# A gather held until an earlier one has landed, in a batched matmul with gathered matrices

## The diff under test

The gather of T[1]'s second pair waits until T[0]'s second pair has landed; T[2] and T[3], issued behind it by the same engine, follow. The load of x[1]'s second pair no longer waits for that gather but goes out behind the gather of T[1]'s first pair, as the first pair of x[1] does. x[2] and x[3] still wait for the gather of T[2].

```diff
             sp.dma_start(x_in[1][:, :PAIR], x_by_pair[1][0])._wait_ge(gathers_begun, T1_PAIR0).then_inc(x_pair_loaded[1][0], 16)
-            sp.dma_start(x_in[1][:, PAIR:], x_by_pair[1][1])._wait_ge(gathers_begun, T1_PAIR1).then_inc(x_pair_loaded[1][1], 16)
+            sp.dma_start(x_in[1][:, PAIR:], x_by_pair[1][1])._wait_ge(gathers_begun, T1_PAIR0).then_inc(x_pair_loaded[1][1], 16)
             sp.dma_start(x_in[2][:], x_by_partition[2])._wait_ge(gathers_begun, T2_WHOLE).then_inc(x_loaded[2], 16)
 ...
             for b, h in ((0, 1), (1, 0), (1, 1)):
+                if (b, h) == (1, 1):
+                    pool.wait_ge(t_pair_loaded[0][1], 16)
                 pool.indirect_dma_start(
                     t_in[b][:, h * PAIR:(h + 1) * PAIR].rearrange("p c n -> p (c n)"), None, table_by_pair,
                     bass.IndirectOffsetOnAxis(ap=pair_index[:, b, h:h + 1], axis=0),
                     engine_sem=gathers_begun).then_inc(t_pair_loaded[b][h], 16)
```

## What the kernel has to compute

```python
# x: (32, 512, 512) f32, fwd_steps: (32,) int in 1..98, T: (100, 512, 512) f32
Tb = T[fwd_steps - 1]
return x + jnp.einsum('bij,bjk->bik', Tb, x)
```

## Where the time went without the edit

| | us |
|---|---|
| median of three runs | 65.64 (61.55 to 67.14) |
| the profiled execution's own time | 60.94 |
| span of its slowest core (core 1) | 59.1 |
| spans of all cores | 57.2 to 59.1 |
| busy in the slowest core: TensorE | 52.8 (89%) |
| VectorE | 30.5 (52%) |
| ScalarE | 18.2 (31%) |
| GpSimd | 7.8 (13%) |
| median from issue to landing, x by pairs (4) | 11.8 |
| the same, T by pairs (3) | 12.0 |
| the same, x[2] and x[3] | 19.6 |
| share of the chain of waits: TensorE | 56% |
| the same: the load of x | 20% |

### Profiler output for the unedited kernel

The page is one execution under the profiler, slowest core; times in us unless marked ns, Lnnn a source line. Parts: engine busy times, 40 slices in busy tenths (PEclk is TensorE's granted clock), DMA queues, the critical chain, the costliest instruction groups (busy, mean ns, idle before and its releaser), DMA issues.

```text
span 59.1 us, 601 instructions; the slowest of 8 cores (57.2 to 59.1 us)
## 1 busy us (share of the span) xinstructions
PE 52.8 (89%) x216; PEld 39.7 (67%) x216; DVE 30.5 (52%) x49; ACT 18.2 (31%) x27; POOL 7.8 (13%) x14
## 2 busy tenths in 40 slices
PE   0999993999999974999999999999999999999910
PEld 0543430888688832888888888888888888889900
DVE  1040009690170009899919999999907940404220
ACT  0900074900610067850079909970000000000000
POOL 3007888881000000000000000000000000000000
PEclk9999999999999999999999999999999999999999
DMA  0236993959799999999999995069000059840422
GB/s 0 10 14 241 377 363 97 155 97 169 139 202 324 363 410 416 338 327 299 355 333 344 410 383 227 6 266 421 22 0 0 0 238 383 266 177 11 175 92 89
DMA packets 3042, 12.62 MB, mean 213 GB/s; under 512 B 480, under 2 KB 736, under 8 KB 2144
## 3 DMA queue, kind: packets, MB, share of 16 engines
q1 hardware_dynamic: 2016, 8.26, 39.2%
q0 software_dynamic: 880, 4.19, 26.6%
q10 hardware_dynamic: 144, 0.13, 0.6%
HBM read 8.39 MB, written 4.19 MB: 213 GB/s over the span
## 4 chain that ended last, share of the span: by engine, by line
PE 56%; DMA 20%; issue 12%; DVE 3%; SPq 2%; ACT 2%
DMA x_in<-x 20%; PE y_sum L206 13%; PE y_sum L211 12%; PE y_sum L205 12%; PE y_sum L237 6%; PE y_sum L233 6%; PE y_sum L236 6%; DVE x_low L275 2%; ACT x_high L264 2%; SPq L128 1%; DVE y_out L326 1%; SPq L123 1%; SPq L126 0%
## 5 line engine op out<-in xcount | busy, mean ns | idle before, releaser
L205 PE MATMUL y_sum<-x_high,t_high 128*128 128x512 f32 x44 | 17.4, 395 | 1.0 <-ACT t_high L267 1.0
L206 PE MATMUL y_sum<-x_low,t_high 128*128 128x512 f32 x44 | 17.3, 392 | 0.2 <-DVE x_low L275 0.2
L275 DVE TENSOR_TENSOR x_low<-x_in,x_high 128x1024 fp32r<-128x1024 f32 x8 | 9.8, 1222 | 12.0 <-ACT x_high L264 6.5
L285 DVE TENSOR_TENSOR y_out<-y_sum,x_in 128x512 f32<-128x512 f32 x15 | 9.5, 683 | 6.8 <-PE y_sum L237 5.0
L211 PE MATMUL y_sum<-x_high,t_low 128*128 128x512 f32 x44 | 11.8, 389 | 0.0
L280 DVE TENSOR_TENSOR t_low<-t_in,t_high 128x512 fp32r<-128x512 f32 x15 | 9.7, 683 | 2.8 <-ACT t_high L255 2.8
L205 PEld LDWEIGHTS y_sum<-x_high,t_high 128*128 128x128 f32 x44 | 8.3, 188 | 3.5 <-ACT t_high L267 1.4
L206 PEld LDWEIGHTS y_sum<-x_low,t_high 128*128 128x128 f32 x44 | 8.3, 188 | 2.2 <-DVE x_low L275 0.6
L264 ACT CAST x_high<-x_in 128x1024 fp32r<-128x1024 f32 x6 | 6.3, 1050 | 10.7 <-DMA x_in<-x 10.7
L211 PEld LDWEIGHTS y_sum<-x_high,t_low 128*128 128x128 f32 x44 | 8.3, 188 | 1.7
L178 PE MATMUL y_sum<-zeros 128*128 128x512 f32 x12 | 7.9, 828 | 1.5 <-DVE zeros L288 1.5
(11 more groups left out here) (28 smaller groups left out, 17.6 us busy)
## 6 DMA issues: line engine op xcount, KB each, us to landing
out<-y_out SPq DMA_DIRECT2D x3, 1024.0 KB, 4.6
x_in<-x SPq DMA_DIRECT2D x4, 512.0 KB, 11.8
x_in<-x SPq DMA_DIRECT2D x2, 1024.0 KB, 19.6
out<-y_out SPq DMA_DIRECT2D x3, 256.0 KB, 2.7
out<-y_out SPq DMA_DIRECT2D x1, 128.0 KB, 1.8
out<-y_out ACTq DMA_DIRECT2D x1, 128.0 KB, 1.9
t_in<-table,pair_index POOLq DMA_INDIRECT x3, 12.0
t_in<-table,chunk_index POOLq DMA_INDIRECT x2
```

The costliest lines, as they stand in the source:

```text
L205: first = nc.tensor.matmul(y_sum[s][:, m], high, x_high[s][:, c], start=(c == 0), stop=False)
L206: second = nc.tensor.matmul(y_sum[s][:, m], high, x_low[s][:, c], start=False, stop=False)
L275: nc.vector.tensor_tensor(x_low[b % CUTS][:, c:c + tiles], x_in[b][:, c:c + tiles], x_high[b % CUTS][:, c:c + tiles].bitcast(F32), ALU.sub ...
L285: nc.vector.tensor_tensor(y_out[b][:, m], y_sum[b % CUTS][:, m], x_in[b][:, m], ALU.add)._wait_ge(product_ready, b * TILES + m + 1).then_i ...
```

## A guess before measuring

TensorE was taken to bound the slowest core; ending about 1.2 us of idle time, with its work and the tail unchanged, took that core from 59.1 to about 58.0 us and the median from 65.64 to 64.6 us, range 60.2 to 66.9.

## Timing with the edit

Slower: a run takes 3.2% more time than it did.

| | before | after |
|---|---|---|
| median, us | 63.37 (61.37 to 67.14, six runs) | 65.38 (63.41 to 65.91, six runs) |
| ratio of the times, after to before | | 1.0321, 95% interval 1.0183 to 1.0458 |
| profiled execution, its own time | 60.94 | 65.36 |

The kernel became 3.2% slower; the interval lies wholly above 1, though not wholly above 1.02.

What follows compares the result with a forecast made beforehand.

Steps and rivals of the forecast that it cites:

- x[1]'s first pair would come sooner: Load ahead of batch 1: with fewer rivals for 6 us, landing 2 us sooner would end TensorE's idle time, about 1.2 us.
- the later release of T[2] and x[2] would be made good: At batch 2: gathers and x loads issued 4 to 6 us later cost nothing, as transfers for x[1] are still queued.
- The bad case that the prediction gave: Engines run dry after T[0] lands, x[2] and T[2] 2 us late on slowest core: 67.0 us; slower by over 2%: 0.19.
- one core's wait of 1.2 us was a gain of 1 us for the kernel: Slowest core, ahead of batch 1's first two products: ending about 1.2 us of idle time takes 1.0 us off the kernel.

## Afterwards

### Why the prediction was wrong

**The cause of the 3.2%.** Holding the gather of T[1]'s second pair until T[0]'s second pair had landed left the queue of the loads without any transfer under way for some six microseconds, on the cores where that landing was late, and the gathers did not fill the gap. On cores 0, 3 and 4 the landing came only at 14.7 to 15.9 us, so the gather went out at 15.5 to 16.6 us and T[2] and x[2], which stood behind it, at 17.2 to 19.3 us. By then both pairs of x[1] were in or nearly so. From 19 to 25 us core 4 moved 1.07 MB of gathers, exactly as before, but no load, where it had moved 0.88 MB of loads before. x[2] landed 2.0 us later there (33.24 against 31.25 us), TensorE waited 2.14 us ahead of batch 2 instead of 0.16, and its clock then fell to 1.2 GHz for some 3.5 us, which cost 1.5 us more. Together 1.98 and 1.5, or 3.5 us; the span of that core grew from 58.3 to 61.9 us. With the hold moved on by one gather, so that T[1]'s second pair went out at once and T[2] waited instead, the same core moved 0.82 MB of loads from 19 to 25 us, and the ratio to the kernel before was 0.9983 (0.9912 to 1.0054). With the hold cut from 6.2 and 5.5 us down to 1.4 and 1.0 us, cores 3 and 4 ended at 57.3 and 56.4 us. With the early issue of x[1]'s second pair alone, and no hold, they stayed at 58.5 and 57.9 us, so that half of the change does no harm to these cores by itself. With the hold alone they took 59.6 and 60.4 us, but the kernel only 61.37 to 62.47 us, against 62.97 to 64.05 us with both halves: how much of the 3.2% needs the two together is not settled. Nor is why x[2], asked for at 18.84 us, moved its first bytes only at 25 us.

**That x[1]'s first pair would come sooner** and end TensorE's wait for it: right. On cores 0 to 5 it was cut from 17.3 to 18.8 us after the change, and the largest wait behind it was 0.24 us, against 1.00 us on the slowest core before. Part of this is luck for core 1, which received T[0]'s second pair early this time and ended at 56.7 instead of 59.1 us. Among the cores that received it late the pair came 1.0 us sooner on core 4 and 1.8 us on core 3, and at 18.40 us on core 0, against 21.15 us on core 1 before; among the early ones it came hardly sooner, or later (17.7 to 18.8 us on cores 1, 2 and 5, against 16.8 to 19.1 us on cores 0, 2 and 5 before). The three cores that the hold let go early ended at 56.5 to 56.8 us.

**That the later release of T[2] and x[2] would be made good**, because transfers would still be queued for x[1]: this step failed. ScalarE cut both pairs of x[1] at 18.34 and 20.33 us on core 4, and x[2] was asked for only at 18.84 us: from 18 to 24 us the queue of loads moved 0.18 MB, against 0.83 MB before. The prediction took the transfers still open at the landing of T[0] for enough and did not put a size on them. It also had the release of x[2] moved by 4 to 6 us, from the slowest core; on the three late cores it moved by 6.1 to 6.7 us, on cores 1, 2 and 5 by 3.2 to 4.2 us.

**The bad case that the prediction gave** (the engines run dry between the landing of T[0] and the late gathers, x[2] and T[2] come 2 us late, 67.0 us) was close to what happened: x[2] came 2 us late, T[2] was not waited for. The gap lay behind the late gathers, not ahead of them, and the engines were for the most part busy in it, at half the rate. The case was given a chance of 0.19 for a slowdown of over 2%, and its price of 1.4 us, or 2.1%, lacked the clock: one wait of 2 us was followed by a stretch at 1.2 GHz. In the Trainium skill, TensorE: Matmul & The Clock Gate (What's actually happening) says that the default state is the slow one and that activity releases it; cores 3 and 4 here agree, with granted clocks of 0.50 and 0.51 from 36 to 38 us, behind waits of 1.9 and 2.1 us. Core 0 does not: after 2.0 us of wait its clock stayed at 1.00.

**The number.** The measured median of 65.38 us lies within the stated range of 60.2 to 66.9 us, but only because the range was as wide as the spread of the times before. The forecast was a gain of 1.0 us (59.1 to 58.0 us on the slowest core is 1.1, carried on as 1.0), and the kernel lost 3.2%.

**That one core's wait of 1.2 us was a gain of 1 us for the kernel**: too simple. The time is that of the slowest of eight, and the hold is longest where it can be afforded least. In each of the pairs 0 and 1, 2 and 3, 4 and 5 one core received T[0]'s second pair 2 to 4 us after the other (15.85 against 12.12 us on cores 0 and 1), was held that much longer and ended later (60.6 against 56.7 us). The HBM Reference of the Trainium skill (Specifications (TRN2)) says that the two cores of a domain share its bandwidth; that sharing is what makes one of the two late was not tested here. A pair at its limit does not explain the gap of core 4: cores 4 and 5 together moved 475 and 564 GB/s from 18 to 21 and from 21 to 24 us, where they had moved 590 and 661 before.

**Two simpler explanations were tried and fell.** Late x[2] alone: with x[2] and x[3] held until x[1]'s first pair had landed, and no gather held, cores 0, 3 and 4 took 58.2 to 58.4 us, with x[2] asked for at 16.9, 18.9 and 19.6 us. And late x[2] as the only fault of the change: with x[2] released early beside the held gather, the bytes were back (7.33 MB by 30 us on core 4) but went to x[2] and x[3], T[1]'s second pair was cut at 28.65 us, and TensorE waited 2.57 us for it. A held gather loses either the bytes or its place. Whether the ratio of 0.9983 hides a small gain on some cores stays open.

### What to carry to other kernels

Before holding back a transfer to favour another, count what each queue has left to move through the longest hold that any core sees, at the rate of that stage (here some 0.3 MB in a microsecond): whatever waits behind the held one in issue order counts as held too, and add the time until the next transfer moves its first bytes (here 3 to 6 us for x[2] on cores 0, 3 and 4). Do not count on one queue to take up the time that the other leaves. Read this on every core, not on the slowest alone, for a hold on a landing is longest on the cores that are already late. And price a new wait of TensorE of about 2 us at up to nearly twice its length, since the clock may fall behind it.

### What the runs showed of the hardware

- A busy queue of gathers was no sign of full use. On core 4 from 19 to 25 us it moved 1.07 MB both with loads beside it (56.1% of the engines' time) and almost alone (90.2%). Alone it moved 30 to 41 packets in a microsecond from 20 to 23 us, which with rows of 4 KB was 123 to 168 GB/s, and 39 packets from 24 to 25 us, which with rows of 8 KB was 311 GB/s; the queue of loads alone moved 112 packets of mostly 4 KB, 401 GB/s, from 17 to 18 us. What holds the gathers to this rate was not tested. DMA: Bandwidth & Descriptors of the Trainium skill (Queues, rings and completion order) says that each engine takes turns between the queues that have work; the rows with both queues fit this (58.4% and 43.3% of the engines' time before, from 18 to 24 us).
- Waits of TensorE of 1.40 us (core 4 with the hold alone), 1.54, 1.9, 2.0, 2.1 and 2.6 us, each with up to 0.24 us behind it, were followed within 3 us by a stretch of granted clock near 0.50 (1.2 GHz); waits of 1.61, 2.0 and 2.2 us on other cores, and the 1.00 us of core 1 before, were followed by none. So the length of the wait alone did not decide it.
